# The first group's last two steps, product with the gate and sum with x, go from GpSimd to VectorE, ahead of the last normalisation

## The chip, the cores and the metric

The kernel runs on the 8 cores of one Trainium2 chip. Each core works on its own 512 rows of the input, with nothing exchanged between cores. The metric is the time on the device in microseconds of the slowest core; lower is better.

## The reference

What is computed, cut to what matters:

```python
def reference(x, wq, bq, wu, bu, gamma, beta, fc1_q, s1, b1, fc2_q, s2, b2):
    xn = layernorm(x)
    q = xn @ wq.T + bq                      # keys and values are q as well
    # reshaped to 16 heads, softmax over all places of a head
    s = (softmax(qh @ qh.T / sqrt(256)) @ qh).reshape(x.shape) @ wu.T + bu
    h = layernorm(xn) * gamma + beta        # weights of both layers are int32 with scales
    u = xn + 0.5 * (silu(h @ w1 + b1) @ w2 + b2)
    g = silu(u)
    return x + s * g
```

x has the shape 2 x 2048 x 256. The last line is what the change is about: the product of s with the gate g, and the sum with x.

## The kernel before

A core's 512 rows are four groups of 128 (GROUPS). The attention of a group goes through 16 chunks, and for each TensorE computes two halves of scores (L1176), ScalarE their exponentials into a ring of six (L581), and TensorE weighs the values with them (L1216). All of that runs in one order written out by hand (PE_ORDER): the feed-forward network, whose products are the "side" units (L1158, L1168), is threaded between the chunks. Every engine has its own program and waits on semaphores for the others. 

When a group's 16 chunks are weighed, VectorE normalises it (`normalise`): two transposes from PSUM (L841), two reciprocals (L846), two products with them (L853, `attn<-acc_T,rden`, both operands in SBUF) and two transposes (L861). TensorE then projects the group (`project`, L1234 and for the last group L1241). The projection with its bias, s, is saved into `s_cols` (in the trace: hT): for groups 0 and 1 by VectorE in the loop (`save_s`, L878), for group 2 by ScalarE (`save_s2`, L569), for group 3 by VectorE, already multiplied by the gate (L880).

The gate (in the trace: hn) is there only near the end: `gate_of` (L829) comes two chunks after the last of the network's products, the check `is_it_wide` (L959, L961) one chunk later; its flag `wide` says whether a second, slower pass is needed, which these inputs don't need. What is left then is the product with the gate and the sum with x for each group, into `res` (in the trace: xn):

- groups 0 and 1 (IN_LOOP is 2): GpSimd, in `finish`, a product (L510) and a sum (L513) for each;
- group 2: VectorE, in `finish_second_last` (L895, L897), after the last normalisation;
- group 3: VectorE, in `save_s` (L880, L885), the last work of all.

Between the last normalisation and the last projection TensorE runs twelve matmuls that only keep it busy (`keep_warm`, L1041). SP stores the groups in the order 0, 1, 2, 3 (`store`, L421), each when its semaphore says that it is ready, and then waits for all four (L432).

Of the kernel before, what the change touches and what calls it, by code (L numbers as in the profile page):

```python
# [9 lines left out]
ALU = mybir.AluOpType  # L10
# [9 lines left out]
GROUPS = ROWS // P  # L20
EH = EMB // P
# [16 lines left out]
IN_LOOP = GROUPS - 2  # L38
# [83 lines left out]
def build_program():  # L122
# [17 lines left out]
    with ExitStack() as ctx:  # L140
# [3 lines left out]
        def sem(name):  # L144
            return ctx.enter_context(nc.semaphore(name))
# [19 lines left out]
        xT = sb("xT", [P, GROUPS, EH, P])  # L165
# [156 lines left out]
        s2_saved = sem("s2_saved")  # L322
        gated = sem("gated")
        res_ready = sem("res_ready")
        res2_gated = sem("res2_gated")
        res2_ready = sem("res2_ready")
        last_res_ready = sem("last_res_ready")
# [9 lines left out]
        def rows_of(g):  # L337
            return slice(g * P, (g + 1) * P)
# [8 lines left out]
        def saved_count(again, g):  # L347

            return EH * (again * (GROUPS - 1) + min(g, IN_LOOP))
# [29 lines left out]
        @block.sync  # L379
        def _(sp):  # L380
            sp.dma_start(x_in[:, 0, :], x_rows[:, 0, :]).then_inc(x_loaded[0], 16)
            sp.dma_start(wq_sb[:, :, :], wq_t).then_inc(wq_loaded, 16)
            sp.dma_start(xT[:, 1:GROUPS, :, :].rearrange("p g h n -> p g (h n)"), x_cols[:, 1:GROUPS, :]).then_inc(x_cols_loaded, 16)
            sp.dma_start(x_in[:, 1:GROUPS, :], x_rows[:, 1:GROUPS, :]).then_inc(x_loaded[1], 16)
            sp.wait_ge(x_loaded[1], 16)
            sp.dma_start(bq_bc, bq_rows).then_inc(bq_rows_loaded, 16)
            sp.dma_start(cols[:, :], columns).then_inc(cols_loaded, 16)
            sp.dma_start(w1_int[:, :], fc1_q).then_inc(w_loaded[0], 16)
            sp.dma_start(w2_int[:, :], fc2_q).then_inc(w_loaded[1], 16)
            sp.dma_start(wu_sb[:, :, :], wu_t).then_inc(late_loaded, 16)  # L390
            sp.dma_start(xT[:, 0, :, :].rearrange("p h n -> p (h n)"), x_cols[:, 0, :]).then_inc(late_loaded, 16)

            def stack(g, part, key_place, query_place):

                flat = part[:, g - 1, :, :].bitcast(F32)
                for copy in range(COPIES):
                    for place in key_place:
                        start = copy * K_ROWS + place * HD
                        sp.dma_start(keys[start:start + HD, g, :, :].bitcast(F32)
                                     .rearrange("d (c h) n -> d c (h n)", h=EH),  # L400
                                     flat.rearrange("p h n -> p (h n)")).then_inc(stacked[g], 16)
                    for place in query_place:
                        start = copy * K_ROWS + place * HD
                        sp.dma_start(queries[start:start + HD, g, :, :].bitcast(F32), flat[:, copy, :])\
                            .then_inc(stacked[g], 16)

            for g in range(1, GROUPS):
                sp.wait_ge(q_hi_ready, 1 if g < LATER else 2)
                stack(g, q_hi, (0, 2), (0, 1))
                sp.wait_ge(q_lo_ready, 1 if g < LATER else 2)  # L410
                stack(g, q_lo, (1, 3), (2, 3))

            def store(again):
                for g in range(GROUPS):
                    if g < IN_LOOP:
                        sp.wait_ge(res_ready, again * IN_LOOP + g + 1)
                    elif g < GROUPS - 1:
                        sp.wait_ge(res2_ready, again + 1)
                    else:
                        sp.wait_ge(last_res_ready, EH * (again + 1))  # L420
                    sp.dma_start(out_cols[:, :, rows_of(g)].rearrange("h p n -> p h n"), res[:, g, :, :])\  # L421
                        .then_inc(stored, 16)

            def stack_shift(row, tile):
                for half, shifts in enumerate((y_hi, y_lo)):
                    sp.dma_start(shifts[row:row + 1, :, :].bitcast(F32).rearrange("p f n -> p (f n)"),
                                 tile[half * CHUNKS // 2:(half + 1) * CHUNKS // 2, :].bitcast(F32)).then_inc(shift_stacked, 16)

            store(0)
            sp.wait_ge(wide_ready, 1)  # L430
            is_wide = sp.value_load(wide[0:1, 0:1])
            sp.wait_ge(stored, 16 * GROUPS)  # L432
            with sp.If(is_wide):
                sp.dma_start(w1_again[:, :], fc1_q).then_inc(w_loaded[0], 16)
                sp.dma_start(w2_again[:, :], fc2_q).then_inc(w_loaded[1], 16)
                sp.wait_ge(neg_ready, 2)
                stack_shift(0, neg_hi)
                stack_shift(1, neg_lo)
                store(1)
                sp.wait_ge(stored, 2 * 16 * GROUPS)  # L440

        @block.gpsimd
        def _(pool):
# [59 lines left out]

            def finish(again):

                for g in range(IN_LOOP):
                    pool.wait_ge(s_saved, saved_count(again, g) + EH)
                    if again:
                        pool.wait_ge(stored, 16 * GROUPS)
                    pool.tensor_tensor(res[:, g, :, :], s_cols[:, g, :, :], gate[:, :, rows_of(g)], ALU.mult)\  # L510
                        .then_inc(gated, 1)
                    pool.wait_ge(gated, again * IN_LOOP + g + 1)
                    pool.tensor_tensor(res[:, g, :, :], res[:, g, :, :], xT[:, g, :, :], ALU.add)\  # L513
                        .then_inc(res_ready, 1)

# [89 lines left out]
        def _(dve):  # L605
# [257 lines left out]
            def save_s(again, g):  # L863
                n = group_count(again, g)
                if g < GROUPS - 1:
                    if again:
                        dve.wait_ge(gated, IN_LOOP * again)
                else:

                    dve.wait_ge(gate_ready, EH * (again + 1))  # L870
                    dve.wait_ge(late_loaded, 32)
                    if again:
                        dve.wait_ge(stored, 16 * GROUPS)
                for h in range(EH):
                    dve.wait_ge(s_in_psum, EH * n + h + 1)
                    s_part, bias = s_place(g, h), bu_c[:, h:h + 1]
                    if g < GROUPS - 1:
                        dve.tensor_scalar(s_cols[:, g, h, :], s_part, bias, None, ALU.add).then_inc(s_saved, 1)  # L878
                    else:
                        dve.scalar_tensor_tensor(out=s_cols[:, g, h, :], in0=s_part, scalar=bias, in1=gate[:, h, rows_of(g)],  # L880
                                                 op0=ALU.add, op1=ALU.mult).then_inc(s_saved, 1)
                if g == GROUPS - 1:
                    for h in range(EH):
                        dve.wait_ge(s_saved, saved_count(again, g) + h + 1)
                        dve.tensor_tensor(res[:, g, h, :], s_cols[:, g, h, :], xT[:, g, h, :], ALU.add)\  # L885
                            .then_inc(last_res_ready, 1)

            def finish_second_last(again):
                g = GROUPS - 2
# [73 lines left out]
            def side_at(i, behind):  # L963
                if (i, behind) in SIDE_PLACES:
                    what = SIDE_PLACES[i, behind][0]
                    if what in INDEX:
                        side(what)
                    else:
                        save_s(0, what[1])

            for i, (_, _, chunks, _) in enumerate(STEPS):
                side_at(i, False)
                for t in chunks:
                    g, c = divmod(t, CH)
                    if c == CH - 1 and g < GROUPS - 1:
                        normalise(0, g)
                        if g < 2:
                            excesses(g)
                    if t == CHECKED_AT:
                        is_it_wide()  # L980
                    for h in range(EH):
                        if t == SIDE_AT["fc2", h, FC - 1] + 2:
                            gate_of(0, h)
                side_at(i, True)
            normalise(0, GROUPS - 1)
            finish_second_last(0)
            save_s(0, GROUPS - 1)
# [3 lines left out]
            with dve.If(is_wide):  # L991
# [32 lines left out]
                for g in range(GROUPS):  # L1024
                    normalise(1, g)
                    if g < IN_LOOP:
                        save_s(1, g)
                finish_second_last(1)
                save_s(1, GROUPS - 1)

# [308 lines left out]
```

## Time and profile before

| | us |
|---|---|
| median of 3 runs | 169.28 |
| lowest and highest | 169.17, 169.33 |
| span of the profiled execution, slowest core (core 4) | 168.1 |
| PE busy in the span | 155.6 (93%) |
| ACT busy | 141.9 (84%) |
| DVE busy | 74.0 (44%) |
| POOL busy | 34.9 (21%) |

The profile is of one execution and shows the span from the first to the last instruction of a core; the time of a run holds 1.2 us more, which lie around it. PE is TensorE, PEld its loading of weights, ACT ScalarE, DVE VectorE, POOL GpSimd, SP the engine that issues the stores. A row of the timeline that merges two neighbouring instructions (x2) gives the time from the start of the first to the end of the second.

### The profile page before, as it was taken

To read this page: it belongs to the slowest core of one execution; us is meant where nothing else is said; L and a number is where in the kernel's file an instruction comes from. 1 tells how busy PE (TensorE), PEld (TensorE's weight loads), DVE (VectorE), ACT (ScalarE), POOL (GpSimd) and SP (SyncE) were. 2 spreads that over 40 slices of the span, in tenths; PEclk is the share of its full clock that TensorE was granted. 3 is DMA by queue.
4 is the path that set the end of the run, shared out by engine and by line. 5 is a ranking of instruction groups with operands and counts; after the bars stand their busy time and mean duration, and the time that the engine had idled before them with its cause. 6 is when DMAs were issued, how large, how long until landed. Compare 5 with 4: busy or idle time off the path is not lost.

```text
span 168.1 us, 3194 instructions; the slowest of 8 cores (165.9 to 168.1 us)
## 1 busy us (share of the span) xinstructions
PE 155.6 (93%) x969; PEld 62.9 (37%) x969; DVE 74.0 (44%) x165; ACT 141.9 (84%) x150; POOL 34.9 (21%) x48
## 2 busy tenths in 40 slices
PE   6898899999999999999999999999999999999830
PEld 6575343333342333433333334333333333322520
DVE  0556668554525943245537731141152433132650
ACT  3137789999999999999999999999999899999300
POOL 6023405375001304043522130040000000000600
PEclk9999999999999999999999999999999999999997
DMA  4738900899999999800000000000000000000140
GB/s 83 197 55 234 330 17 0 111 116 117 119 111 129 119 111 122 83 4 0 0 0 2 4 0 0 0 4 0 0 4 0 2 0 0 4 0 0 31 101 12
DMA packets 9464, 9.34 MB, mean 56 GB/s; under 512 B 1121, under 2 KB 8674, under 8 KB 9186
## 3 DMA queue, kind: packets, MB, share of 16 engines
q1 hardware_dynamic: 9440, 9.07, 38.2%
q8 instruction: 10, 0.16, 0.7%
q14 instruction: 12, 0.10, 0.3%
q10 hardware_dynamic: 2, 0.00, 0.0%
HBM read 3.83 MB, written 0.52 MB: 26 GB/s over the span
## 4 chain that ended last, share of the span: by engine, by line
PE 86%; issue 4%; DVE 3%; ACT 3%; DVEq 0%; POOL 0%; ACTq 0%; POOLq 0%
PE accs L1216 36%; PE scores L1176 24%; PE accs L1158 6%; PE accs L1168 6%; PE accs L1065 2%; PE scores L1041 2%; ACT ring L581 2%; PE accs L1145 1%; PE accs L1052 1%; PE accs L1234 1%; PE scores L1065 1%; PE scores L1083 1%; DVE q_rows L645 1%; PE scores L1071 1%; PE accs L1035 1%
## 5 line engine op out<-in xcount | busy, mean ns | idle before, releaser
L581 ACT ACTIVATE ring<-scores,shift 128x1024 f32<-128x1024 f32 x128 | 132.4, 1125 | 5.4 <-PE scores L1176 4.7
L1216 PE MATMUL accs<-ring,values 128*32 128x512 f32 x512 | 66.2, 602 | 1.4 <-DVE q_rows L645 0.7
L1176 PE MATMUL scores<-queries,keys 64*128 64x512 f32 x256 | 49.4, 452 | 0.8 <-DVE keys L736 0.3
L1176 PEld LDWEIGHTS scores<-queries,keys 64*128 64x128 f32 x256 | 21.7, 184 | 45.4 <-issue 44.6
L823 DVE SCALAR_TENSOR_TENSOR u_half<-accs,s_eighth,u_half 128x512 f32<-128x512 f32 x14 | 10.5, 751 | 28.7 <-PE accs L1168 28.7
L1216 PEld LDWEIGHTS accs<-ring,values 128*32 128x32 f32 x512 | 11.3, 108 | 25.0 <-issue 24.8
L499 POOL TENSOR_SCALAR y_hi<-y_sb 128x512 fp32r<-128x512 f32 x8 | 5.0, 625 | 56.5 <-DVE y_sb L812 56.5
L803 DVE SCALAR_TENSOR_TENSOR y_pre<-accs,cols,y_pre 128x512 f32<-128x512 f32 x8 | 6.0, 751 | 12.6 <-PE accs L1158 12.6
L501 POOL TENSOR_TENSOR y_lo<-y_sb,y_hi 128x512 fp32r<-128x512 f32 x8 | 10.3, 1287 | 1.2
L799 DVE TENSOR_SCALAR y_pre<-accs,cols 128x512 f32<-128x512 f32 x8 | 6.5, 808 | 9.2 <-PE accs L1158 9.2
L510 POOL TENSOR_TENSOR xn<-hT,hn 128x256 f32<-128x256 f32 x2 | 1.5, 730 | 43.1 <-DVE hn L829 43.1
L1158 PE MATMUL accs<-hT_lo,w_hi 128*128 128x512 f32 x16 | 7.9, 492 | 0.5 <-DVEq L934 0.3
L1168 PE MATMUL accs<-y_lo,w_hi 128*128 128x512 f32 x16 | 8.0, 497 | 0.1
L1041 PE MATMUL scores<-ones 128*128 128x128 f32 x26 | 5.3, 357 | 1.4 <-POOL ones L444 1.4
L1168 PE MATMUL accs<-y_hi,w_hi 128*128 128x512 f32 x16 | 6.3, 396 | 0.0
L1158 PE MATMUL accs<-hT_hi,w_hi 128*128 128x512 f32 x16 | 6.3, 395 | 0.0
L1041 PEld LDWEIGHTS scores<-ones 128*128 128x128 f32 x26 | 4.7, 263 | 2.2 <-issue 2.0
L1158 PEld LDWEIGHTS accs<-hT_lo,w_hi 128*128 128x128 f32 x16 | 3.0, 186 | 6.8 <-issue 6.8
L812 DVE SCALAR_TENSOR_TENSOR y_sb<-y_tanh_sb,y_pre 128x512 f32<-128x512 f32 x8 | 5.4, 681 | 0.0
L1168 PEld LDWEIGHTS accs<-y_lo,w_hi 128*128 128x128 f32 x16 | 3.0, 186 | 6.4 <-issue 6.4
L559 ACT ACTIVATE y_tanh_sb<-y_pre 128x512 f32<-128x512 f32 x8 | 5.2, 645 | 0.1
L903 DVE TENSOR_REDUCE w_top<-w_hi 128x1 f32<-128x2048 f32 x2 | 4.5, 2240 | 0.0
(119 smaller groups left out, 115.7 us busy)
## 6 DMA issues: line engine op xcount, KB each, us to landing
w_int<-fc_q SPq DMA_DIRECT2D x2, 1024.0 KB, 9.3
keys<-q_hi SPq DMA_DIRECT2D x12, 128.0 KB, 7.9
keys<-q_lo SPq DMA_DIRECT2D x12, 128.0 KB, 8.4
queries<-q_hi SPq DMA_DIRECT2D x12, 64.0 KB, 7.7
queries<-q_lo SPq DMA_DIRECT2D x12, 64.0 KB, 8.5
out_cols<-xn SPq DMA_DIRECT2D x4, 128.0 KB, 2.8
xT<-x_cols SPq DMA_DIRECT2D x1, 384.0 KB, 6.0
x_in<-x_rows SPq DMA_DIRECT2D x1, 384.0 KB, 6.5
```

What stands on the lines that cost most here:

```text
L501: pool.tensor_tensor(y_lo[:, f, :], y[f % 2], y_hi[:, f, :].bitcast(F32), ALU.subtract)\
L559: act.activation(y_tanh[f % 2], y_pre[:, f % 3, :], ACT.Tanh, scale=0.5).then_inc(y_tanh_ready, 1)
L581: act.activation(ring[:, n % RING, :], score_ps[n % SCORE_SLOTS], ACT.Exp, bias=0.0 if again else shift[:, g:g + 1], scale=SCALE).then_inc ...
L799: dve.tensor_scalar(pre, bank_of(again, unit), s1_c[:, f, 0:1], b1_c[:, f:f + 1], ALU.mult, ALU.add)\
L803: dve.scalar_tensor_tensor(out=pre, in0=bank_of(again, unit), scalar=s1_c[:, f, 1:2], in1=pre, op0=ALU.mult, op1=ALU.add).then_inc(side_fr ...
L812: dve.scalar_tensor_tensor(out=y[f % 2], in0=y_tanh[f % 2], scalar=1.0, in1=y_pre[:, f % 3, :], op0=ALU.add, op1=ALU.mult).then_inc(y_read ...
L823: dve.scalar_tensor_tensor(out=u_half[:, h, :], in0=bank_of(again, unit), scalar=s2_eighth[:, h, f:f + 1], in1=(u_half if f else x_half)[: ...
L1041: pe.matmul(place[:, 0:P], ones[:, :], ones[:, :], start=True, stop=True)
L1158: mm = pe.matmul(place, w[:, k * F + f * P:k * F + (f + 1) * P], (hT_hi, hT_lo)[lo][:, k, :], start=(i == 0), stop=(i == len(parts) - 1))
L1168: mm = pe.matmul(place, w[:, f * EMB + h * P:f * EMB + (h + 1) * P], (y_hi, y_lo)[lo][:, f, :], start=(i == 0), stop=(i == len(parts) - 1))
L1176: mm = pe.matmul(target[:, b * QT:(b + 1) * QT], keys[half, g, c, :], queries[half, g, 4 * h:4 * h + 4, :].rearrange("p c n -> p (c n)"), ...
L1216: mm = pe.matmul(acc_ps[g % 2][q * VW:(q + 1) * VW, :], values[:, g, c, :], ring[:, (2 * t + q // 2) % RING, q % 2 * QT:(q % 2 + 1) * QT], ...
```

## The change

VectorE gets a new function, `finish_first`, which does for group 0 what GpSimd's `finish` did, in a product and a sum of 128x256 over the whole group. It is called behind the loop, ahead of the last normalisation. GpSimd's `finish` keeps group 1 alone. The store of group 0 waits for a semaphore of its own (`res0_ready`). The diff, with the parts for the second pass left in where they share a line:

```diff
@@ store (SP)
-                    if g < IN_LOOP:
-                        sp.wait_ge(res_ready, again * IN_LOOP + g + 1)
+                    if g == 0:
+                        sp.wait_ge(res0_ready, again + 1)
+                    elif g < IN_LOOP:
+                        sp.wait_ge(res_ready, again * (IN_LOOP - 1) + g)
@@ finish (GpSimd)
-                for g in range(IN_LOOP):
+                for g in range(1, IN_LOOP):
                     pool.wait_ge(s_saved, saved_count(again, g) + EH)
...
-                    pool.wait_ge(gated, again * IN_LOOP + g + 1)
+                    pool.wait_ge(gated, again * (IN_LOOP - 1) + g)
@@ VectorE
+            def finish_first(again):
+                dve.wait_ge(s_saved, saved_count(again, 0) + EH)
+                dve.wait_ge(gate_ready, EH * (again + 1))
+                dve.wait_ge(late_loaded, 32)
+                if again:
+                    dve.wait_ge(stored, 16 * GROUPS)
+                dve.tensor_tensor(res[:, 0, :, :], s_cols[:, 0, :, :], gate[:, :, rows_of(0)], ALU.mult).then_inc(res0_gated, 1)
+                dve.wait_ge(res0_gated, again + 1)
+                dve.tensor_tensor(res[:, 0, :, :], res[:, 0, :, :], xT[:, 0, :, :], ALU.add).then_inc(res0_ready, 1)
@@ behind the loop (VectorE)
                 side_at(i, True)
+            finish_first(0)
             normalise(0, GROUPS - 1)
             finish_second_last(0)
             save_s(0, GROUPS - 1)
```

VectorE's instructions at the end of the loop, before. L959 and L961 are the check and its flag, L841 to L861 the last normalisation, L895 and L897 group 2's finish:

```order
L959 TENSOR_REDUCE excess_all<-accs 1x1
L961 TENSOR_SCALAR wide<-excess_all 1x1
L841 STREAM_TRANSPOSE acc_T<-accs 128x256 x2
L846 RECIPROCAL rden<-acc_T 128x8 x2
L853 TENSOR_TENSOR attn<-acc_T,rden 128x128 x2
L861 STREAM_TRANSPOSE attn_T<-attn 128x128 x2
L895 TENSOR_TENSOR xn<-hT,hn 128x256
```

The same place now, with the changed kernel's line numbers (L845 to L865 are the normalisation):

```order
L974 TENSOR_REDUCE excess_all<-accs 1x1
L976 TENSOR_SCALAR wide<-excess_all 1x1
L899 TENSOR_TENSOR xn<-hT,hn 128x256
L901 TENSOR_TENSOR xn<-xn,xT 128x256
L845 STREAM_TRANSPOSE acc_T<-accs 128x256 x2
L850 RECIPROCAL rden<-acc_T 128x8 x2
L857 TENSOR_TENSOR attn<-acc_T,rden 128x128 x2
L865 STREAM_TRANSPOSE attn_T<-attn 128x128 x2
L910 TENSOR_TENSOR xn<-hT,hn 128x256
```

The product and the sum of group 0 (L899, L901) stand between the flag and the normalisation.

GpSimd's last instructions before, from the network's last rounding (L501) to the reading of the flag (L522):

```order
L501 TENSOR_TENSOR y_lo<-y_sb,y_hi 128x512
L510 TENSOR_TENSOR xn<-hT,hn 128x256
L513 TENSOR_TENSOR xn<-xn,xT 128x256
L510 TENSOR_TENSOR xn<-hT,hn 128x256
L513 TENSOR_TENSOR xn<-xn,xT 128x256
L522 TENSOR_LOAD wide
```

And now, where L514 and L517 are group 1's pair:

```order
L505 TENSOR_TENSOR y_lo<-y_sb,y_hi 128x512
L514 TENSOR_TENSOR xn<-hT,hn 128x256
L517 TENSOR_TENSOR xn<-xn,xT 128x256
L526 TENSOR_LOAD wide
L527 COMPARE_AND_BRANCH
```

One pair is gone, and group 1's stands where group 0's was. The programs of TensorE and ScalarE are the same.

## Rows read from the trace of the kernel before

**Rows 1.** The cores: span and mean granted TensorE clock.

```profile
core 4: 168.1 us, clock 0.994
...
core 7: 165.9 us, clock 0.994
```

**Rows 2.** The chain that ended last, in time: start, us, what.

```profile
156.41 1.10 PE accs L1216 x8
...
159.07 0.60 issue
...
160.12 0.92 PE scores L1241 x6
```

**Rows 3.** DVE's timeline, the end: start, us, instruction [idle time before it].

```profile
156.35 0.14 DVE L961 TENSOR_SCALAR wide<-excess_all 1x1 int32<-1x1 f32 x1
157.67 0.78 DVE L841 STREAM_TRANSPOSE acc_T<-accs 128x256 f32<-128x256 f32 x2 [1.17 <-PE accs L1216]
...
158.72 1.03 DVE L853 TENSOR_TENSOR attn<-acc_T,rden 128x128 f32<-128x128 f32 x2
159.67 0.49 DVE L861 STREAM_TRANSPOSE attn_T<-attn 128x128 f32<-128x128 f32 x2
160.10 0.42 DVE L895 TENSOR_TENSOR xn<-hT,hn 128x256 f32<-128x256 f32 x1
160.62 0.43 DVE L897 TENSOR_TENSOR xn<-xn,xT 128x256 f32<-128x256 f32 x1
```

**Rows 4.** POOL's timeline, the end.

```profile
156.38 0.73 POOL L510 TENSOR_TENSOR xn<-hT,hn 128x256 f32<-128x256 f32 x1 [43.15 <-DVE hn L829]
157.26 0.73 POOL L513 TENSOR_TENSOR xn<-xn,xT 128x256 f32<-128x256 f32 x1
157.94 0.73 POOL L510 TENSOR_TENSOR xn<-hT,hn 128x256 f32<-128x256 f32 x1
158.81 0.79 POOL L513 TENSOR_TENSOR xn<-xn,xT 128x256 f32<-128x256 f32 x1
```

**Rows 5.** L853's eight products (ns min/median/max), one alone, and timelines of earlier normalisations.

```profile
L853 DVE TENSOR_TENSOR attn<-acc_T,rden x8: 277/292/817, 55.8 to 158.9; 128x128 f32<-128x128 f32 x8
...
158.72 0.29 DVE L853 TENSOR_TENSOR attn<-acc_T,rden 128x128 f32<-128x128 f32 x1
...
91.12 0.50 DVE L853 TENSOR_TENSOR attn<-acc_T,rden 128x128 f32<-128x128 f32 x2
91.54 0.50 DVE L861 STREAM_TRANSPOSE attn_T<-attn 128x128 f32<-128x128 f32 x2
...
55.84 0.55 DVE L853 TENSOR_TENSOR attn<-acc_T,rden 128x128 f32<-128x128 f32 x2
...
54.76 1.28 POOL L501 TENSOR_TENSOR y_lo<-y_sb,y_hi 128x512 fp32r<-128x512 f32 x1
```

**Rows 6.** Timelines of DVE and POOL from 17 to 20 us.

```profile
18.28 1.38 DVE L675 TENSOR_SCALAR ln_half<-ln_mv 128x3 f32<-128x3 f32 x1
19.57 0.15 DVE L678 TENSOR_SCALAR ln_half<-ln_mv 128x4 f32<-128x4 f32 x1
...
17.74 1.90 POOL L467 TENSOR_SCALAR w_hi<-w_int 128x2048 fp32r<-128x2048 int32 x1 [2.07 <-DMA w_int<-fc_q]
```

**Rows 7.** Timelines of PE and ACT, the end.

```profile
158.40 1.50 PE L1041 MATMUL scores<-ones 128*128 128x128 f32 x12
160.12 1.13 PE L1241 MATMUL scores<-attn_T,wu_sb 128*128 128x128 f32 x8 [0.21 <-DVE attn_T L861]
...
158.94 0.63 ACT L569 ACTIVATE hT<-accs,cols 128x128 f32<-128x128 f32 x2 [2.67 <-PE accs L1234]
```

**Rows 8.** The stores: SP's timeline, L421's issues (ns), landings of all and of the fourth.

```profile
158.08 4.64 SPq L421 DMA_DIRECT2D out_cols<-xn  x4
...
162.22 0.50 SPq L421 DMA_DIRECT2D out_cols<-xn  x1
...
L421 SPq DMA_DIRECT2D out_cols<-xn x4: 372/402/497, 158.1 to 162.2; - x4
...
DMA to landing us min/median/max: 1.9/2.8/5.4
...
out_cols<-xn SPq DMA_DIRECT2D x1, 128.0 KB, 5.4
```

More of the change, by code:

```diff
@@ L324, in build_program @@
         res_ready = sem("res_ready")
+        res0_gated = sem("res0_gated")
+        res0_ready = sem("res0_ready")
         res2_gated = sem("res2_gated")
@@ L866, in save_s @@
                     if again:
-                        dve.wait_ge(gated, IN_LOOP * again)
+                        dve.wait_ge(gated, (IN_LOOP - 1) * again)
+                        dve.wait_ge(res0_gated, again)
                 else:
@@ L1027, in _ @@
                         save_s(1, g)
+                finish_first(1)
                 finish_second_last(1)
```

## The prediction

> **What bounds the kernel now.** I read the cores first: core 4 is the slowest, with a span of 168.1 us, and core 7 needs 165.9 [rows 1]. The profile of core 4 is the account that I work in; 168.1 is its span, and the median run of 169.28 us has 1.2 us more around it, which the change has no hold on. So a shift of the end of core 4's chain is added to 169.28.
>
> Then I read the chain of work that ended last, in order of time. In the last 12 us it runs from TensorE's last weighing through VectorE's last normalisation, the last projection on TensorE and VectorE's finish of the last rows to the last store. One piece in it is odd: 0.60 us of "issue" between the two products of the normalisation (L853) and the transposes behind them (L861), with no engine named [rows 2]. VectorE's timeline shows the place: the two products take from 158.72 to 159.75, 1.03 us for two tiles of 128x128, and the next instruction starts 0.95 after the first of them began [rows 3]. GpSimd's timeline shows what runs beside it: the add of its second pair, from 158.81 to 159.60 [rows 4]. In the second group's normalisation the same step takes 0.42 from L853 to L861 (91.12 to 91.54), and the shortest of the eight products is 277 ns, the longest 817; the first of the last pair took 0.29, so the 817 is the second, which started when GpSimd's add had the way [rows 5]. So a VectorE instruction that reads two operands from SBUF stands still while a GpSimd instruction of the same kind moves its data.
>
> Two other places say when it is let go. In the last normalisation the second product ends at 159.75, 0.15 behind GpSimd's 159.60; it needs 0.28, so it began to move 0.13 before GpSimd's recorded end [rows 3 to 5]. Early in the kernel a tensor_scalar of 3 columns took 1.38 us, 18.28 to 19.66, beside GpSimd's 17.74 to 19.64; its like of 4 columns takes 0.15, so it moved at 19.51, again 0.13 before [rows 6]. A milder case agrees: in the first group's normalisation GpSimd's 54.76 to 56.04 lets go at 55.91, the first product began at 55.84, and the pair took 0.55 where 0.50 is usual [rows 5].
>
> The other direction is in the same place: GpSimd's add beside the first product took 0.79, its twin 0.73 [rows 4], so it waited 0.06 for a VectorE product of 128 columns that began at 158.72. VectorE thus let go at 158.87, some 0.15 after its start. For 256 columns I add the difference between the 0.42 of L895 and the 0.28 of L853, 0.14, and get 0.29 [rows 3, 5].
>
> **The change part by part.** *What goes.* GpSimd loses its first pair (product, add); the pair of the second group moves to the place of the first and runs from 156.38 to 157.99 at the durations it has now [rows 4]. Nothing of GpSimd's then lies beside L853, and the step L853 to L861 falls from 0.95 to 0.42: minus 0.53 on the chain, if nothing else is late next.
>
> *What is added.* VectorE gets a product and an add of 128x256 between the flag of the check (L961) and the last normalisation. Their like, L895 and L897, take 0.42 and 0.43 with 0.10 between them, 0.95 in all [rows 3]. The cover is VectorE's idle time ahead of the normalisation: the flag ends at 156.49 and the transposes start at 157.67, 1.17 us that end with TensorE [rows 3]. By duration alone the pair fits, with 0.2 to spare. But GpSimd's pair starts at 156.38, 0.1 ahead of it, and now the two pairs lie side by side. Worked out with the offsets above:
> - GpSimd's product 156.38 to 157.11 lets go at 156.98. VectorE's product, ready from 156.5, moves then and ends at 157.40.
> - VectorE lets go at 156.98 + 0.29 = 157.27. GpSimd's add, due at 157.26, starts in effect at once and ends at 157.99; at most it is stretched by the 0.06 seen above.
> - VectorE's add is due at 157.50, 0.10 behind its product. GpSimd lets go at 157.86, so it ends at 157.86 + 0.43 = 158.29.
> - VectorE starts an instruction that waits for nothing 0.06 to 0.08 before the one ahead has ended (L861's pair ends at 160.16 and L895 starts at 160.10 [rows 3]; in the second group 91.62 and 91.54 [rows 5]). So the transposes start at 158.22 in place of 157.67: 0.55 late, and 0.61 with GpSimd's stretch.
>
> *The sum.* plus 0.55 (to 0.61), minus 0.53: the last transposes of the normalisation start 0.02 to 0.08 us later than now. All behind them shifts alike: the last projection waits for them [rows 2, 7], ScalarE's two saves end at 159.57, before L895 needs them [rows 3, 7], and L897 and TensorE's projection end together as they do now.
>
> *What caps a gain.* If the normalisation came earlier, TensorE would not follow it far. Its twelve filling matmuls (L1041) run from 158.40 to 159.90 in program order ahead of the last projection, and that starts at 160.12 after an idle time of 0.21 [rows 7]. So no more than 0.21, or 0.28 with the usual overlap of neighbours, can be won there, whatever VectorE saves. The 0.53 is therefore only there to pay for the 0.55; alone it would bring half of it.
>
> *The stores.* They are issued by SP in the order of the groups. The first one now waits for VectorE's add (158.29 plus the 0.1 that SP takes, against 158.08 now [rows 8]), the second, ready on GpSimd at 157.99, is queued behind it and leaves one issue later (up to 0.5 [rows 8]), at 158.9, against 159.60 + 0.1 = 159.7 now. The third and the fourth hang on the chain. The fourth is issued at 162.2, and what ends the span is its landing, 5.4 us, the longest of the four, whose median is 2.8 [rows 3, 8]. I cost the stores at nothing: both early ones are on their way before the third (L897 ends at 161.05). The bound is what one landing differs from another, 2.8 against 1.9 for the quickest [rows 8]; little of that can reach the last store, and I allow 0.1 to 0.2 either way.
>
> **A page's rule.** The Trainium skill, "SBUF — State Buffer", section "SBUF: two separate sides", says that VectorE and GpSimd share one port pair as an exclusive lock, which the instruction that starts first holds for its whole length while the other fully blocks. The row of 817 ns agrees with the blocking; the offset of 0.13 before the recorded end speaks against the strict length, and the next case is what the strict reading would do here.
>
> **The rivals.**
> - *Held to the recorded end (slower).* VectorE's product moves at 157.11 and ends at 157.53; GpSimd's add runs from there to 158.26; VectorE's add moves at 158.26 and ends at 158.69, the transposes start at 158.62, 0.95 late. Less 0.53 it is plus 0.42: 169.70, plus 0.25%. It decides against my forecast once the three handovers in a row cost 0.3 us more than I take. For it: both handovers with two VectorE instructions in play are not in the trace. Against: three rows give 0.13 before the end.
> - *VectorE's add goes first.* If GpSimd is slow to take the port at 157.27, VectorE's add, due at 157.50, gets in ahead of it, ends at 157.93, the normalisation is 0.2 late (157.87), and saves 0.53. That would be minus 0.33, but the cap makes it minus 0.2 to 0.28: 169.05. Against it: GpSimd took its turn at 158.87 in the trace, ahead of a VectorE product due at 158.93.
> - *Fully hidden.* VectorE's pair doesn't wait at all and ends by 157.5. Then the whole 0.53 is saved and the cap leaves minus 0.28: 169.00, minus 0.17%. The 817 ns speak against it.
> - *The tail.* The landing of the last store moves with the new spacing of the stores. Of a size I can't work out; 0.35 or more would decide the sign.
>
> **How the numbers follow.** The forecast, no change, has a chance of 0.60 and 169.3 us. Held to the end 0.18 (169.70), VectorE's add first 0.08 (169.05), hidden 0.04 (169.00), the tail 0.10, of which 0.03 beyond the bound on the fast side and 0.02 on the slow side. A measurement of this kernel tells some 0.2%, 0.34 us, from no change. Both of the middle rivals lie within that by the cap, so faster gets 0.07 (the tail's 0.03, and 0.04 for a cap that I have misread), slower 0.20 (held, and the tail's 0.02), and 0.73 is left. The range takes in the held case and both gains: 168.95 to 169.75.
>
> **What would show it.** Right: GpSimd has one pair, near 156.4 to 158.0; VectorE's new product is recorded at 0.8 to 0.9 us in place of 0.42 and its add at about 0.8 in place of 0.43; the last normalisation starts 0.5 to 0.6 later against TensorE's last weighing, with no idle time ahead of it; its L853 pair takes 0.50; the last projection starts 3.7 us behind the start of the last weighing, as now (156.41 and 160.12 [rows 2]). Wrong: a new pair at its plain durations (hidden), a start of the normalisation 0.9 late (held), or one 0.2 late with GpSimd's add stretched (VectorE first). If L853 is still long, the saving itself was misread, and the kernel is slower by 0.5.

## The result and the profile after

The changed kernel takes 168.97 us (median of 22 runs) against 169.32 for the kernel before, measured beside it: a ratio of 0.9973, with a 95% interval of 0.9962 to 0.9984. It is 0.27% faster, some 0.4 us, where no change was forecast. The few runs in which the cores of one die were slowed at a lower clock are left out of all ratios and means of spans. The time is 0.02 us above the low end of the range, but the direction is not the one that was forecast.

The slowest core of the profiled execution is now core 6. From the view of the cores:

```profile
core 6: 167.0 us, clock 0.997
...
core 7: 166.2 us, clock 0.993
```

DVE's timeline of the changed kernel, core 6, at the end (start, us, instruction); L845 to L865 are the last normalisation:

```profile
156.57 0.14 DVE L976 TENSOR_SCALAR wide<-excess_all 1x1 int32<-1x1 f32 x1
156.81 0.80 DVE L899 TENSOR_TENSOR xn<-hT,hn 128x256 f32<-128x256 f32 x1
157.72 0.77 DVE L901 TENSOR_TENSOR xn<-xn,xT 128x256 f32<-128x256 f32 x1
158.41 0.77 DVE L845 STREAM_TRANSPOSE acc_T<-accs 128x256 f32<-128x256 f32 x2
...
159.45 0.50 DVE L857 TENSOR_TENSOR attn<-acc_T,rden 128x128 f32<-128x128 f32 x2
159.86 0.50 DVE L865 STREAM_TRANSPOSE attn_T<-attn 128x128 f32<-128x128 f32 x2
...
161.85 0.49 DVE L890 TENSOR_TENSOR xn<-hT,xT 128x128 f32<-128x128 f32 x2
```

POOL's timeline, the same place:

```profile
156.60 0.73 POOL L514 TENSOR_TENSOR xn<-hT,hn 128x256 f32<-128x256 f32 x1 [43.14 <-DVE hn L833]
157.48 0.73 POOL L517 TENSOR_TENSOR xn<-xn,xT 128x256 f32<-128x256 f32 x1
```

PE's timeline:

```profile
156.62 1.06 PE L1233 MATMUL accs<-ring,values 128*32 128x512 f32 x8 [0.46 <-ACT ring L585]
...
158.61 1.50 PE L1058 MATMUL scores<-ones 128*128 128x128 f32 x12
160.31 1.13 PE L1258 MATMUL scores<-attn_T,wu_sb 128*128 128x128 f32 x8 [0.20 <-DVE attn_T L865]
```

The cores' spans start at different times against the work, so I measure from the start of TensorE's last weighing (156.62 here, 156.41 in [rows 2]). The handovers came out as worked out. VectorE's product is recorded at 0.80 and its add at 0.77, where 0.42 and 0.43 are their plain durations [rows 3]; GpSimd's add is not stretched. The transposes start 1.79 behind the weighing, before 1.26: 0.53 late. L857's pair takes 0.50 in place of 1.03, and the last projection starts 3.69 behind the weighing in place of 3.71. VectorE's last add ends at 162.34, 5.72 behind the weighing, before 5.73 (L885's pair there ends at 162.14). So on the engines the change is worth 0.01 us.

What is shorter lies behind the engines' last recorded work: 167.0 less 162.34 is 4.7 us, before 168.1 less 162.14, 6.0. The stores stand there. From the timelines before (core 4), VectorE's last pair and SP's second store:

```profile
161.66 0.48 DVE L885 TENSOR_TENSOR xn<-hT,xT 128x128 f32<-128x128 f32 x2
...
159.69 0.39 SPq L421 DMA_DIRECT2D out_cols<-xn  x1
```

And after (core 6), of the first two stores and of the last:

```profile
158.58 0.92 SPq L425 DMA_DIRECT2D out_cols<-xn  x2
...
162.41 0.37 SPq L425 DMA_DIRECT2D out_cols<-xn  x1
```

And what the lines of the stores say of their landing, against 1.9/2.8/5.4 in [rows 8]:

```profile
L425 SPq DMA_DIRECT2D out_cols<-xn x4: 372/391/410, 158.6 to 162.4; - x4
...
DMA to landing us min/median/max: 1.9/2.6/4.1
```

The first store leaves 0.3 us later than it did against the weighing (1.96 against 1.67 [rows 8]), the second right behind it, where it had come 1.6 us later (2.47 behind the weighing against 3.28, so 0.8 earlier), and the last at the same place (5.79; 5.81 before). On these cores the longest landing is that of the last store. Over the eight cores the last store's was 5.2, 5.1, 4.6, 4.5, 5.4, 5.6, 4.6 and 4.2 us before, a mean of 4.90, and is 4.1, 4.6, 4.7, 4.0, 4.7, 4.6, 4.1 and 4.6 after, a mean of 4.43. (Here and below such a mean is taken from landings in tenths of a us.)

The DMA view of 158 to 168.2 us shows one more party there, the loading of instructions (queue, packets, MB, share of 16 engines). Before:

```profile
q1 hardware_dynamic: 1088, 0.52, 18.9%
q8 instruction: 2, 0.03, 4.1%
q14 instruction: 6, 0.05, 3.1%
```

After, in the same stretch:

```profile
q1 hardware_dynamic: 1088, 0.52, 19.4%
q8 instruction: 3, 0.05, 3.0%
q14 instruction: 6, 0.05, 1.7%
```

Stores and loading of instructions are under way at once. On these two cores the six packets of q14 took 3.1% of the engines' time before and 1.7% after, beside as many packets of the stores (18.9% and 19.4%), but that is a matter of the core: from 2.5 us ahead of the last store's leaving to its landing, q14's packets took 2.5 to 5.3 us a core before and 2.3 to 6.4 after. What holds in the mean of the cores is q8. The two of its packets, 16 KB each, that start about when the last store leaves took 6.6 us together on core 4 before (the 4.1% above) and 3.8 on core 6 after (the third packet of the 3.0% comes later); over the eight cores the mean is 4.9 before and 4.1 after.

One more instruction reaches to the end, which the timeline doesn't show: TensorE's compare-and-branch over the second pass that isn't taken. Before (core 4) and after (core 6), in ns:

```profile
L1279 PEldq COMPARE_BRANCH  x1: 6291/6291/6291, 161.3 to 161.3; - x1
...
L1296 PEldq COMPARE_BRANCH  x1: 5111/5111/5111, 161.3 to 161.3; - x1
```

It ends 0.04 us ahead of the last landing on core 4 before, 0.11 ahead on core 6 after, and 0.04 to 0.55 ahead on every core of every profile here. So the landing and this branch come to their ends almost together, and counted from the last weighing both came 1.3 us sooner on core 6 than on core 4; a shorter landing alone would hardly have brought more than that margin.

### The profile page after: what moved, and what is told of

The parts are those of the page before. It is cut to its first block, busy times and chain, and to the rows that moved or that the text cites. A ratio compares the mean times of both kernels' runs of the same rounds, so it can differ in the third digit from the quotient of the medians.

```text
span 167.0 us, 3196 instructions; the slowest of 8 cores (166.1 to 167.0 us)
## 1 busy us (share of the span) xinstructions
PE 155.8 (93%) x969; PEld 63.0 (38%) x969; DVE 74.7 (45%) x167; ACT 142.0 (85%) x150; POOL 33.4 (20%) x46
## 4 chain that ended last, share of the span: by engine, by line
PE 86%; issue 4%; DVE 4%; ACT 2%; DVEq 0%; POOL 0%; ACTq 0%; POOLq 0%
PE accs L1233 35%; PE scores L1193 25%; PE accs L1175 6%; PE accs L1185 6%; PE accs L1082 2%; PE scores L1058 2%; PE accs L1162 1%; PE accs L1069 1%; PE accs L1251 1%; ACT ring L585 1%; PE scores L1082 1%; PE scores L1100 1%; DVE q_rows L649 1%; PE scores L1088 1%; PE accs L1052 1%
## 5 line engine op out<-in xcount | busy, mean ns | idle before, releaser
L514 POOL TENSOR_TENSOR xn<-hT,hn 128x256 f32<-128x256 f32 x1 | 0.7, 732 | 43.1 <-DVE hn L833 43.1
```

## The experiments

Three theories for the shorter end: the second store's departure (theory 1), GpSimd's earlier end (theory 2), or neither (theory 3). All ratios are to the kernel before, run on the same chip.

**The changed kernel again.** No edit.

> The changed kernel itself, as the measure for the next three on the same chip. In its first profile VectorE's chain was as worked out (the last projection started 3.69 us behind the last weighing, before 3.71), and what was shorter is the time from VectorE's last add to the end of the span: 4.70 us on the slowest core against 5.94. Theory 1 (the second store leaves 0.8 us earlier and so keeps out of the way of the last one), theory 2 (GpSimd, done 1.6 us earlier, is out of the way) and theory 3 (neither: the first profile of the kernel before had a long end by chance and the gain is of another kind) all expect 0.996 to 0.998 of the kernel before; a ratio of 1.000 would say that the gain doesn't repeat.

Measured: 168.93 us against 169.33, ratio 0.9979 (0.9966 to 0.9993). The gain repeats. The last store's landing has a mean of 4.44 over the cores.

**The second store late again.**

```diff
                     elif g < IN_LOOP:
                         sp.wait_ge(res_ready, again * (IN_LOOP - 1) + g)
+                        sp.wait_ge(s2_saved, EH * (again + 1))
```

> The changed kernel, but SP waits, ahead of the second store, for ScalarE's save of the third group's rows, so that this store leaves where it left before the change (2.45 us ahead of VectorE's last add's end, in place of 3.24). Nothing else moves. Theory 1: the gain is gone, ratio 0.999 to 1.001, and the end behind VectorE's last add is some 0.4 us longer in the mean of the cores. Theory 2 and 3: 0.997 as the changed kernel.

Measured: 169.36 us, ratio 1.0012 (0.9996 to 1.0027). The gain is gone, as theory 1 has it. SP's timeline shows the second store, issued at 160.27 on a core where the last add ends at 162.36, so 2.1 us ahead, and 0.3 us later against the last weighing than before the change:

```profile
160.27 0.38 SPq L426 DMA_DIRECT2D out_cols<-xn  x1
```

The part on the profile missed: in the one profiled execution the last store's landing has a mean of 4.51, only 0.07 above the run before. One execution samples eight landings; the times are the firmer witness here.

**GpSimd's end late again.**

```diff
             finish(0)
+            pool.wait_ge(s2_saved, EH)
             pool.wait_ge(wide_ready, 1)
```

> The changed kernel, but GpSimd waits for ScalarE's save of the third group's rows before it reads the flag and branches, so that it reaches its end where it did before the change (2.6 us ahead of VectorE's last add's end in place of 4.3). Theory 2: the gain is gone, 0.999 to 1.001. Theory 1 and 3: 0.997.

Measured: 168.80 us, ratio 0.9967 (0.9951 to 0.9983). GpSimd branches 3.9 us behind the start of the last weighing, before the change 3.1, so no earlier end of it is left, and the gain is there all the same. Theory 2 falls.

**Both waits.**

> Both waits of the two runs before this one. Theory 1 and theory 2, alone or together: 0.999 to 1.001. Theory 3, or a cause in the layout of the programs: 0.997 still.

Measured: 169.26 us, ratio 1.0003 (0.9991 to 1.0016), the last store's landing 4.89 in the mean. It agrees with theory 1 and speaks against a cause in the layout of the programs, which is the same as in the other three but for two waits. The intervals of the two runs with the second store late don't overlap those of their two twins with it early.

**The kernel before, with an early second store.** This is theory 1 without anything of the change.

```diff
-                    if g < IN_LOOP:
+                    if g == 1:
+                        sp.wait_ge(x_cols_loaded, 16)
+                    elif g < IN_LOOP:
                         sp.wait_ge(res_ready, again * IN_LOOP + g + 1)
...
-                    sp.dma_start(out_cols[...], res[:, g, :, :])
+                    sp.dma_start(out_cols[...], xT[:, g, :, :] if g == 1 else res[:, g, :, :])
```

> The kernel before, except that the second store sends the rows of x as they were loaded, in place of the second group's result (that part of the output is left out), and so leaves right behind the first store, about 3.5 us ahead of the end of VectorE's last add, in place of 2.45. GpSimd's two pairs and VectorE's product of 817 ns stay. Theory 1 (the second store's time alone makes the gain): 0.996 to 0.998, though nothing on VectorE has changed. Theory that the gain comes from VectorE's or GpSimd's work: 1.000.

Measured: 169.00 us against 169.11, ratio 0.9985 (0.9970 to 1.0000): in the direction of theory 1, at the edge of what the interval allows. The second store leaves 1.1 us earlier than in the kernel before, so 0.3 more than the change itself moved it. VectorE's timeline is that of before, with the stalled pair in it:

```profile
159.10 1.03 DVE L855 TENSOR_TENSOR attn<-acc_T,rden 128x128 f32<-128x128 f32 x2
160.06 0.49 DVE L863 STREAM_TRANSPOSE attn_T<-attn 128x128 f32<-128x128 f32 x2
```

SP's timeline has the two first stores together:

```profile
158.46 0.41 SPq L423 DMA_DIRECT2D out_cols<-xn  x1
158.97 0.41 SPq L423 DMA_DIRECT2D out_cols<-xT  x1
```

The landing of the last store has a mean of 4.31.

**The same beside its twin.** The repeat, and the same store sent late: the twin differs in one wait ahead of the second store.

```diff
                     if g == 1:
                         sp.wait_ge(x_cols_loaded, 16)
+                        sp.wait_ge(s2_saved, EH * (again + 1))
```

> The kernel before with the second store sent early from the rows of x, once more (the second group's part of the output is left out), now beside its twin with the store late. Theory 1: 0.997 to 0.9985 (the first time gave 0.9985, an interval of 0.997 to 1.000), and 0.002 to 0.004 under its twin.

> The twin: the same store of the rows of x (the second group's part of the output is left out), but sent behind ScalarE's saves, about 2.1 us ahead of the end of VectorE's last add where the kernel before has 2.45. Theory 1: 1.000 to 1.002. If what is sent, and not when, had made the difference, it gives what the early one gives.

Measured: early 168.69 us, 0.9982 (0.9967 to 0.9998); late 169.12 us, 1.0005 (0.9990 to 1.0019); the kernel before 169.17. The early one is 0.23% under its twin, though the two intervals still touch, and the last store's landing has a mean of 4.38 against 4.75. Sending x instead of the result doesn't make the gain; when the store leaves does.

**No second store.** SP's loop over the groups skips group 1.

> The kernel before without the second store at all (the second group's part of the output is left out). If the second store costs time by being under way when the last ones and the loading of instructions behind the branches start, leaving it out gives at least what sending it early gives: 0.995 to 0.998. If only its place in SP's order counted, 1.000.

Measured: 168.78 us, ratio 0.9983 (0.9966 to 0.9999), the landing 4.21 in the mean. Leaving the store out gives what sending it early gives, as far as the intervals tell: sent early, it seems to be out of the way altogether.

**The spans of all cores.** A run's time is that of its slowest core. The mean span of the eight cores, over the runs of a version, is known to 0.03 to 0.06 us (one standard error) and tells the same more sharply:

| | this version | kernel before, same round | difference, us |
|---|---|---|---|
| changed kernel again | 166.67 | 167.03 | -0.36 |
| changed, GpSimd's end late | 166.58 | 167.03 | -0.45 |
| changed, second store late | 167.01 | 167.03 | -0.02 |
| changed, both late | 166.97 | 167.03 | -0.06 |
| before, second store early | 166.57 | 166.94 | -0.37 |
| the same again | 166.50 | 166.90 | -0.40 |
| its twin, store late | 166.78 | 166.90 | -0.12 |
| before, no second store | 166.46 | 166.90 | -0.44 |

The early store in the kernel before gives as much as the whole change does, and with the store late next to nothing of the change is left.

**The kernel before without GpSimd's second pair.** `finish` on GpSimd loops over group 0 alone, and the second store is the late one of above.

> The kernel before without GpSimd's pair for the second group (that part of the output is left out; its store sends the rows of x, at about the time at which it leaves now). This takes the stall out of VectorE's product at no cost on VectorE. By the prediction's terms: L853's pair takes 0.50 in place of 1.03, the last transposes start 0.53 earlier, but the last projection only 0.2 to 0.28 earlier, since the twelve filling matmuls end at the same time. Ratio 0.998 to 0.999. If nothing caps it: 0.997 (0.53 us).

Measured: 168.89 us against 169.11, ratio 0.9982 (0.9963 to 1.0000). DVE's timeline:

```profile
158.06 0.78 DVE L844 STREAM_TRANSPOSE acc_T<-accs 128x256 f32<-128x256 f32 x2 [1.17 <-PE accs L1219]
...
159.11 0.49 DVE L856 TENSOR_TENSOR attn<-acc_T,rden 128x128 f32<-128x128 f32 x2
159.52 0.50 DVE L864 STREAM_TRANSPOSE attn_T<-attn 128x128 f32<-128x128 f32 x2
...
161.59 0.48 DVE L888 TENSOR_TENSOR xn<-hT,xT 128x128 f32<-128x128 f32 x2
```

And PE's:

```profile
156.79 1.07 PE L1219 MATMUL accs<-ring,values 128*32 128x512 f32 x8 [0.46 <-ACT ring L584]
...
158.78 1.50 PE L1044 MATMUL scores<-ones 128*128 128x128 f32 x12
160.12 1.06 PE L1244 MATMUL scores<-attn_T,wu_sb 128*128 128x128 f32 x8
```

The stall is GpSimd's second pair: without it L856's pair takes 0.49. From L844 to L864 it is 1.46 us in place of 2.00, 0.54 less. The cap is real but looser than I took it: the projection starts 3.33 behind the last weighing, 0.38 earlier than before, not 0.2 to 0.28. There is no idle time ahead of it, and it starts 0.16 before the recorded end of the filling matmuls, where I had counted on 0.07. VectorE's last add ends 5.28 behind the weighing, 0.45 earlier.

The time has less than that, 0.18%. Here the second store leaves only 0.8 us ahead of the third, and on five of the eight cores SP then needed 0.7 to 1.4 us to issue the third store and 0.9 to 3.1 for the last, where 0.4 is usual; on four of them the last one left 0.2 to 0.6 us late. Core 0's issues without the second one, in ns:

```profile
L424 SPq DMA_DIRECT2D out_cols<-xn x3: 417/677/2488, 158.5 to 162.1; - x3
```

**GpSimd's add behind VectorE's.** The changed kernel with one wait more.

```diff
                     pool.wait_ge(gated, again * (IN_LOOP - 1) + g)
+                    pool.wait_ge(res0_ready, again + 1)
                     pool.tensor_tensor(res[:, g, :, :], res[:, g, :, :], xT[:, g, :, :], ALU.add)\
```

> The changed kernel, but GpSimd's add waits until VectorE's add is done. By the worked out handovers: VectorE's product ends 0.29 behind GpSimd's, its add takes its plain 0.43 and ends 0.5 behind the product, the normalisation starts 0.2 later than in the kernel before in place of 0.6, GpSimd's add then lies beside the transposes, which don't wait for it, and is over before L857's products begin. The last projection starts 0.2 to 0.28 us earlier against the last weighing (3.41 to 3.5 in place of 3.69), where the filling matmuls cap it. The second store leaves as in the changed kernel. Ratio 0.995 to 0.997 against the kernel before, 0.001 to 0.002 under the changed kernel.

Measured: 168.52 us against 169.11, ratio 0.9962 (0.9946 to 0.9977). DVE's timeline:

```profile
156.37 0.80 DVE L900 TENSOR_TENSOR xn<-hT,hn 128x256 f32<-128x256 f32 x1
157.28 0.42 DVE L902 TENSOR_TENSOR xn<-xn,xT 128x256 f32<-128x256 f32 x1
157.62 0.77 DVE L846 STREAM_TRANSPOSE acc_T<-accs 128x256 f32<-128x256 f32 x2
...
158.66 0.49 DVE L858 TENSOR_TENSOR attn<-acc_T,rden 128x128 f32<-128x128 f32 x2
...
161.06 0.48 DVE L891 TENSOR_TENSOR xn<-hT,xT 128x128 f32<-128x128 f32 x2
```

POOL's has the add over by 158.57, before L858 begins:

```profile
157.84 0.73 POOL L518 TENSOR_TENSOR xn<-xn,xT 128x256 f32<-128x256 f32 x1 [0.95 <-DVE xn L902]
```

And PE's:

```profile
156.18 1.07 PE L1234 MATMUL accs<-ring,values 128*32 128x512 f32 x8 [0.46 <-ACT ring L586]
...
159.53 1.13 PE L1259 MATMUL scores<-attn_T,wu_sb 128*128 128x128 f32 x8
```

The add takes its plain 0.42 and the normalisation starts 1.44 behind the weighing, 0.18 late. The last projection starts 3.35 behind it, a little earlier than expected, 0.36 ahead of before, and the last add ends at 5.36, 0.37 ahead.

**One filling matmul less**, WARM's third number 5 in place of 6.

> The run before this one with five filling matmuls of the kind in place of six (ten records in place of twelve, 0.25 us less), so that TensorE is free 0.25 earlier. If the cap is the filling matmuls, the last projection starts another 0.1 to 0.15 earlier (VectorE's transposes are next), ratio 0.994 to 0.996. If something else caps it, as the run before.

Measured: 168.70 us, ratio 0.9966 (0.9953 to 0.9979). PE's timeline:

```profile
156.74 1.07 PE L1234 MATMUL accs<-ring,values 128*32 128x512 f32 x8 [0.46 <-ACT ring L586]
...
158.73 1.28 PE L1059 MATMUL scores<-ones 128*128 128x128 f32 x10
160.08 1.13 PE L1259 MATMUL scores<-attn_T,wu_sb 128*128 128x128 f32 x8
```

The projection starts 3.34 behind the weighing, as with twelve. So the filling matmuls don't bound this version; VectorE's normalisation does. My expectation of another 0.1 to 0.15 missed because the cap was misread, as the run without the second pair shows.

**GpSimd's add behind VectorE's, again.**

> The version in which GpSimd's add waits for VectorE's, once more, as the candidate that beats both: VectorE's last add ends 0.36 us earlier behind the last exponential than in the kernel before (5.52 against 5.88), the second store leaves at 2.63 behind the last exponential as in the changed kernel (2.62). 0.995 to 0.997 (the first time gave 0.9962).

Measured: 168.60 us against 169.17, ratio 0.9967 (0.9953 to 0.9982). Both runs of this version beat the kernel before by 0.33 to 0.38%. Against the changed kernel (0.9973 and 0.9979) it is lower each time, by 0.06 to 0.17%, but the intervals overlap, so that it beats that one too is likely and not shown; the changed kernel with GpSimd's end late had 0.9967 as well. The mean span of the cores is 0.52 and 0.47 us under the kernel before, where the changed kernel has 0.36 and, with GpSimd's end late, 0.45. Of the 0.36 us that VectorE and TensorE gain over the changed kernel, no more than 0.3 reaches the time. The landing of the last store has a mean of 4.69 and 4.51 in its two profiles, against 4.43 and 4.44 for the changed kernel: with the last store 0.35 earlier and the second one where it was, the stores are closer together again. That this is what eats the rest was not tried.

## Why the prediction was wrong

- *The stall and its source* (GpSimd's add holds VectorE's second product, 0.53 on the chain): right. The pair is 0.50 after, and 0.49 with GpSimd's pair left out.
- *The handovers* (0.55 to 0.61 late): right in kind, and the size was 0.53. VectorE's product ended 0.28 behind GpSimd's (157.61 against 157.33), its add 0.28 behind GpSimd's second, as the offset of 0.13 says.
- *The sum on the engines* (0.02 to 0.08 later): measured 0.01 to 0.02 earlier. The case of a port held to the recorded end is out. With it goes the strict reading of the lock in the Trainium skill, "SBUF — State Buffer", section "SBUF: two separate sides": the trace agrees on the blocking, and ends it 0.13 before the recorded end of the instruction that holds the way.
- *The cap* (0.21 to 0.28): mis-sized, 0.38 by the run without the second pair. It bore on two rivals only.
- *The stores*: this is the step that failed. "I cost the stores at nothing", since both early ones are on their way before the third, with 0.1 to 0.2 either way. The second store leaves 0.8 us earlier against the weighing, as worked out, and the cost of that was not nothing. In the kernel before, sent 1.1 us earlier, it is worth 0.15 to 0.18%, 0.25 to 0.3 us, where the bound was 0.1 to 0.2; in the changed kernel, sent 1.2 us later, it costs 0.33% (0.9979 and 1.0012). A shift of just 0.8 was not run. I had seen that the landing of the last store, 5.4 against a quickest of 1.9, ends the span, and did not ask what makes it three times as long, nor what else ends beside it. The rival named "the tail" was the true one; I gave it no size and a chance of 0.03 on the fast side.
- *What stays open*: by which way the second store reaches the end. In the kernel before it left at 159.69 on core 4 and landed 2.7 us later, at 162.4, just after the last one had left (162.22). Between them lie the third store and the loading of instructions. The trace points to the loading: on core 4 ten of the sixteen signals of the last store's landing came 1.8 to 1.9 us after its issue, as with a quick store, and the other six 3.8 to 5.4 after it; and over the 72 last landings of nine profiles (those of the table above but the last row, and the two of the comparison itself) the landing's length goes with the end of the later of q8's two packets, measured from the last weighing, with a correlation of 0.86. That these packets hold the store up is argued from this and was not tried, nor how an earlier second store shortens them; TensorE's branch ends with them and with the landing. The last store's landing took 5.0 us or more in none of 40 cases in the five of these profiles with the second store early, and in 10 of 32 in the four with it late, though in none of the eight of the changed kernel with the store late. In the other profiles it did so in none of 8 without the second store, none of 8 without GpSimd's second pair, and 2 of 24 with GpSimd's add behind VectorE's.

## What to carry to other kernels

When a change lets a transfer leave at another time, cost the end of the kernel as a stretch of its own: take the landing of the last store on every core, compare it with the quickest, and ask what is under way with it. Where VectorE and GpSimd both work on operands in SBUF, lay their instructions side by side and let each wait for the other's release: a pair that fits by duration can still come out half a microsecond late, and on the engines one wait on GpSimd (0.36 us) was worth more than the move itself (0.01).

## What was unexpected of the hardware

- The second store, 128 KB, issued 3.2 us ahead of the end of the last work in place of 2.1, made the changed kernel 0.33% faster, though it has landed either way before the last store is issued or shortly after (it took 2.1 to 3.2 us to land).
- TensorE's compare-and-branch over a second pass that isn't taken stood for 4.9 to 6.5 us at the end of the kernel, and its end and that of the last store's landing lay within 0.55 us on every core of every profile.
- VectorE's transposes out of PSUM were not stretched beside GpSimd's product of 128x256: in the kernel before L841's pair took 0.78 with GpSimd's pair beside it [rows 3, 4] and takes 0.77 without.
